# Four consecutive edges per partition, attributes twice in the record, and short lists whose next gathers precede the scatters

### What does this kernel compute?

```python
def reference(x, src, dst, edge_attr_32, edge_weight, edge_weight1, ...):
    edge_index = jnp.stack([src, dst])
    batch0 = jnp.zeros((100000,), jnp.int32)
    h = jnp.maximum(_layernorm(x, axis=-1), 0.0)
    x = x + _L0_gnn_ref(h, edge_index, L0_gnn_W3, ...)   # twice: D^-1/2 (A+I) D^-1/2 h, summed over dst, then a linear map
    h = jnp.maximum(_layernorm(x, axis=-1), 0.0)
    x = x + _L1_gnn_ref(h, src, dst, edge_weight, L1_gnn_t)   # Taylor series of expm(-t A) h; A sums w * h[dst] over src
    h = jnp.maximum(_layernorm(x, axis=-1), 0.0)
    x = x + _L2_gnn_ref(h, edge_index, edge_attr_32, L2_gnn_u, batch0, ...)   # sum, max and mean of attributes over src, MLP
    h = jnp.maximum(_layernorm(x, axis=-1), 0.0)
    x = x + _L3_gnn_ref(h, edge_index, edge_weight1, L3_gnn_W, L3_gnn_b)   # max over dst of relu([x_i, x_j - x_i] @ W.T + b)
    return x
```

### What was edited?

Partition p of a chunk holds the edges 4p to 4p+3 of it, in place of the edges p, 125+p, 250+p and 375+p, so that the tables of 64 features move in pieces of 1 KB. TensorE reads or writes every fourth column where it turns a tile, and the sort reads its broadcast keys by lanes. The record holds the attributes twice and one load brings them for the edge layer, from ScalarE's queue. The lists' loads and gathers run ahead; list 2 writes its terms to a table of its own (filled with zeros at the start), which the edge layer adds, in place of adding them to the series. Where more than 125 edges remain after list 5, the full Taylor loop takes its old place with the new layout; on these inputs it does not run.

```diff
-PAYW = HEAD + ATTR + C
+PAYW = HEAD + 2 * ATTR + C
...
-    terms = [nc.dram_tensor(f"terms{i}", [NR, TW], f32).ap() for i in range(3)]
+    terms = [nc.dram_tensor(f"terms{i}", [NR, TW], f32).ap() for i in range(4)]
     series = nc.dram_tensor("series_by_place", [NR, C], f32).ap()
 
     lists = {k: nc.dram_tensor(f"list{k}", [NR, 4], f32).ap() for k in range(2, LISTS + 2)}
 
-    tile_rows = lambda a: a.rearrange("(r e) -> r e", e=2 * P)
-    tile_major = lambda a: a.rearrange("(t p) -> p t", p=P)
-    chunk_rows = lambda a, c: a[bass.ds(c * CE, CE), :].rearrange("(u p) f -> p u f", p=P)
+    tile_rows = lambda a: a.rearrange("(r e) -> r e", e=CE)
+    chunk_rows = lambda a, c: a[bass.ds(c * CE, CE), :].rearrange("(p u) f -> p u f", u=U)
+
+    lane = lambda a, u: a.rearrange("f (p u) -> f u p", u=U)[:, u, :]
+    by_lane = lambda a: a.rearrange("p (c u) -> p u c", u=U)
...
-                ins = pe.transpose(ps[0:f, u * P:(u + 1) * P], X[:, u, 0:f], ident[0:P, 0:P])
+                ins = pe.transpose(lane(ps[0:f, 0:CE], u), X[:, u, 0:f], ident[0:P, 0:P])
...
-                ins = pe.transpose(ps[0:P, u * f:(u + 1) * f], S[0:f, u * P:(u + 1) * P], ident[0:f, 0:f])
+                ins = pe.transpose(ps[0:P, u * f:(u + 1) * f], lane(S[0:f, :], u), ident[0:f, 0:f])
...
-                    for table in (terms[0], terms[2]):
+                    for table in (terms[0], terms[2], terms[3]):
...
-                dve.scalar_tensor_tensor(out=self.eq[:, 0:(i + 1) * P], in0=self.src_b[b][:, 0:(i + 1) * P], scalar=self.khl_c[:, i, 0:1],
-                                         in1=earlier[:, (U - 1 - i) * P:], op0=ALU.is_equal, op1=ALU.mult, accum_out=self.occ[:, i:i + 1]).then_inc(self.hot_r, 1)
+                dve.scalar_tensor_tensor(out=r3(self.eq)[:, 0:i + 1, :], in0=by_lane(self.src_b[b][:, :])[:, 0:i + 1, :], scalar=self.khl_c[:, i, 0:1],
+                                         in1=r3(earlier)[:, U - 1 - i:, :], op0=ALU.is_equal, op1=ALU.mult, accum_out=self.occ[:, i:i + 1]).then_inc(self.hot_r, 1)
...
-                    ins = pe.matmul(self.sel[0:P, a, 0:HALF], self.hiT[b][:, i * P:(i + 1) * P], place[:, a * HALF:(a + 1) * HALF],
+                    ins = pe.matmul(self.sel[0:P, a, 0:HALF], lane(self.hiT[b][:, :], i), place[:, a * HALF:(a + 1) * HALF],
...
-                            ins = pe.matmul(bank[7][0:P, u * C:(u + 1) * C], ZL[b][:, u * P:(u + 1) * P], w4_sb[:, :], start=True, stop=True)
+                            ins = pe.matmul(bank[7][0:P, u * C:(u + 1) * C], lane(ZL[b][:, :], u), w4_sb[:, :], start=True, stop=True)
...
-                            sp.dma_start(r3(rec[b])[:, :, HEAD:HEAD + ATTR], chunk_rows(attr, 2 * m + k)).then_inc(rec_in[b], 16)
-                            sp.dma_start(r3(rec[b])[:, :, HEAD + ATTR:], chunk_rows(x1_own, 2 * m + k)).then_inc(rec_in[b], 16)
+                            for at in (HEAD, HEAD + ATTR):
+                                sp.dma_start(r3(rec[b])[:, :, at:at + ATTR], chunk_rows(attr, 2 * m + k)).then_inc(rec_in[b], 16)
+                            sp.dma_start(r3(rec[b])[:, :, HEAD + 2 * ATTR:], chunk_rows(x1_own, 2 * m + k)).then_inc(rec_in[b], 16)
...
-                    sp.dma_start(recs[:, :, :], pay[:, 0:RCNT].rearrange("(t p) a -> p t a", p=P)).then_inc(recs_in, 16)
+                    for u in range(U):
+                        for part in PARTS:
+                            sp.dma_start(recs[:, :, :].rearrange("p (c u) a -> p u c a", u=U)[part, u, :, :],
+                                         pay[:, 0:RCNT].rearrange("(c p u) a -> p u c a", p=P, u=U)[part, u, :, :]).then_inc(recs_in, 16)
...
-                            sp.dma_start(r3(X1[b]), chunk_rows(pay, c)[:, :, HEAD + ATTR:]).then_inc(x1_in[b], 16)
+                            sp.dma_start(r3(X1[b]), chunk_rows(pay, c)[:, :, HEAD + 2 * ATTR:]).then_inc(x1_in[b], 16)
...
-                tin, tout = terms[1 if k == 2 else 2 * (k % 2)], terms[2 * ((k + 1) % 2)]
+                tin, tout = terms[(1, 3, 0, 2)[k - 2]], terms[(3, 0, 2, 0)[k - 2]]
...
-                SENT = 16 * UL * 3
+                rows_in, ix_r, rec_used, got, m_r, mT, mk_r, s_r, l_r, s_back, t_r, l_sent, sent = (sems(nm + n) for n in (
+                    "rows_in", "indices", "rec_used", "gathered", "messages", "mT", "maskT", "scanned", "list_rows", "back", "rows", "list_sent", "sent"))
+                pl, dl, z_r = sem(nm + "indices_link"), sem(nm + "link"), sem(nm + "zero")
+                ADDED = k > 2
+                SENT = 16 * UL * (2 if ADDED else 1)
...
+                        def load(c, b, used):
+
+                            sp.wait_ge(ix_r[b], used)
+                            sp.wait_ge(rec_used[b], used)
+                            for buf, shift, w_ in ((R, 1, 4), (prv_own, 0, 1), (nxt_own, 2, 1)):
+                                sp.dma_start(buf[b][:, :, :], lin[bass.ds(c * CL + shift, CL), 0:w_]
+                                             .rearrange("(u p) f -> p u f", p=P)).then_inc(rows_in[b], 16)
+
+                        load(0, 0, 0)
                         with sp.Fori(0, pairs_of(sp)) as j:
-                            for b in range(2):
-
-                                sp.wait_ge(sent[b], j * SENT)
-                                for buf, shift, w_ in ((R, 1, 4), (prv_own, 0, 1), (nxt_own, 2, 1)):
-                                    sp.dma_start(buf[b][:, :, :], lin[bass.ds((j * 2 + b) * CL + shift, CL), 0:w_]
-                                                 .rearrange("(u p) f -> p u f", p=P)).then_inc(rows_in[b], 16)
+                            load(j * 2 + 1, 1, j)
+                            load(j * 2 + 2, 0, j + 1)
-                        with pool.Fori(0, pairs_of(pool)) as j:
-                            for b in range(2):
-                                pool.wait_ge(ix_r[b], j + 1)
-                                pool.sem_inc(pool_went_on, 1)
-                                for u in range(UL):
-                                    pool.indirect_dma_start(out=G[b][:, u * TW:(u + 1) * TW], out_offset=None, in_=tin,
...
+                        def gathers(b, n):
+
+                            pool.wait_ge(ix_r[b], n + 1)
+                            pool.wait_ge(m_r[b], n)
+                            pool.sem_inc(pool_went_on, 1)
+                            for u in range(UL):
+                                pool.indirect_dma_start(out=G[b][:, u * TW:(u + 1) * TW], out_offset=None, in_=tin,
...
+                        def scatters(b, n):
+                            pool.wait_ge(l_r[b], n + 1)
+                            pool.sem_inc(pool_went_on, 1)
+                            for u in range(UL):
+                                pool.indirect_dma_start(out=lout, out_offset=bass.IndirectOffsetOnAxis(ap=lix[b][:, u:u + 1], axis=0),
+                                                        in_=L[b][:, u, :], in_offset=None,
+                                                        bounds_check=E, oob_is_err=False).then_inc(l_sent[b], 16)
+                            pool.wait_ge(t_r[b], n + 1)
+                            pool.sem_inc(pool_went_on, 1)
+                            for u in range(UL):
+                                at = bass.IndirectOffsetOnAxis(ap=tix[b][:, u:u + 1], axis=0)
+                                pool.indirect_dma_start(out=tout, out_offset=at, in_=TR[b][:, u * TW:(u + 1) * TW],
+                                                        in_offset=None).then_inc(sent[b], 16)
+                                if ADDED:
                                     pool.indirect_dma_start(out=series, out_offset=at, in_=TR[b][:, u * TW:u * TW + C], in_offset=None,
                                                             compute_op=ALU.add).then_inc(sent[b], 16)
+
+                        gathers(0, 0)
+                        with pool.Fori(0, pairs_of(pool)) as j:
+                            gathers(1, j)
+                            scatters(0, j)
+                            gathers(0, j + 1)
+                            scatters(1, j)
...
+                        def indices(c, b, n):
+
+                            ch = Chain(dve, pl, c * KP)
+                            dve.wait_ge(rows_in[b], n * 48 + 48)
...
+                            dve.tensor_copy(gix[b][:, :], dst_).then_inc(ix_r[b], 1)
...
+                        def main(c, b, j):
+                            ch = Chain(dve, dl, c * KM)
+                            at_none = nowhere[:, b * UL:(b + 1) * UL]
+                            dve.wait_ge(l_sent[b], j * (16 * UL))
+                            dve.tensor_copy(L[b][:, :, :], R[b][:, :, :])
+                            ch.link(dve.tensor_tensor(out=tf[b][:, :], in0=R[b][:, :, 0], in1=at_none, op=ALU.subtract))
+                            dve.sem_inc(rec_used[b], 1)
+                            dve.wait_ge(got[b], j * (16 * UL) + 16 * UL)
...
+                            dve.wait_ge(sent[b], j * SENT)
```

(88 more changed lines are left out.)

132 lines of the change are left out of this document (50 added, 82 removed).

### What did one profiled run look like?

One profiled execution on the slowest core, in us unless ns is written; L12 is line 12 of the kernel. 1 busy time (PEld: TensorE's weight loads), 2 busy tenths in 40 slices (PEclk: granted clock), 3 DMA queues, 4 the chain that ended last, 5 costly groups with the idle time before them and its releaser, 6 DMA issues. The chain is left out here.

```text
span 4694.3 us, 50586 instructions
## 1 busy us (share of the span) xinstructions
PE 2673.4 (57%) x9742; PEld 1674.3 (36%) x9742; DVE 2899.6 (62%) x6730; ACT 977.8 (21%) x2625; POOL 3313.0 (71%) x2584
## 2 busy tenths in 40 slices
PE   5725778777767676628888842211455550245554
PEld 3313444444445454425565532211333330022222
DVE  8965777777779999948999941111355540144443
ACT  0002222222223333314444410000000000022221
POOL 6777888888867777728888857765145558788887
PEclk9977888888865655555555555555555555555555
DMA  6112323332345555535555521111034432211211
GB/s 176 21 35 51 63 61 63 63 63 60 65 94 125 124 125 124 125 65 106 116 113 110 114 41 14 13 13 11 3 69 83 84 77 18 28 41 41 42 40 34
DMA packets 836344, 318.55 MB, mean 68 GB/s; under 512 B 762871, under 2 KB 779105, under 8 KB 836053
## 3 DMA queue, kind: packets, MB, share of 16 engines
q1 hardware_dynamic: 674489, 240.35, 22.4%
q0 software_dynamic: 157840, 61.28, 9.8%
q10 hardware_dynamic: 3978, 16.54, 1.2%
HBM read 178.86 MB, written 144.05 MB: 69 GB/s over the span
## 5 line engine op out<-in xcount | busy, mean ns | idle before, releaser
L716 POOL DMA_INDIRECT out_rows<-l_o,l_ixe x400 | 486.0, 1215 | 286.2 <-issue 285.9
L820 PE MATMUL banks<-place,sort_hiT 125*125 125x400 f32 x800 | 404.5, 639 | 56.7 <-DVE sort_hiT L772 53.1
L695 PEld LDWEIGHTS banks<-w_sb,n_z 128*125 128x125 f32 x1600 | 315.9, 305 | 137.9 <-issue 124.9
L709 POOL DMA_INDIRECT c_g<-qs_dst_by_edge,c_ixj x200 | 273.0, 1365 | 115.4 <-issue 115.4
L703 POOL DMA_INDIRECT t_g<-h_by_edge,t_ix x200 | 250.6, 1253 | 144.1 <-ACT t_ix L1484 88.3
L2238 PE MATMUL banks<-ident,l_h 125*64 125x125 f32 x400 | 92.4, 412 | 456.1 <-DVE l_h L219 456.1
L695 PE MATMUL banks<-w_sb,n_z 128*125 128x64 f32 x1600 | 333.9, 395 | 0.0
L358 POOL DMA_INDIRECT xq<-in_x,src_i x200 | 250.2, 1251 | 99.8 <-issue 99.8
L1110 POOL DMA_INDIRECT sorted_edges<-rec,c_ixp x200 | 261.8, 1309 | 61.5 <-issue 60.9
L716 POOL DMA_INDIRECT list<-lrec,t_list_at x200 | 257.2, 1286 | 61.0 <-issue 60.7
L703 POOL DMA_INDIRECT c_words<-node_words,c_ixd x200 | 253.4, 1267 | 61.0 <-issue 61.0
(11 more groups left out here) (380 smaller groups left out, 7309.2 us busy)
## 6 DMA issues: line engine op xcount, KB each, us to landing
n_x<-in_x SPq DMA_DIRECT2D x100, 224.0 KB
n_xb<-in_x SPq DMA_DIRECT2D x100, 224.0 KB
out_rows<-n_o SPq DMA_DIRECT2D x100, 224.0 KB
sort_src<-in_src_pad SPq DMA_DIRECT2D x50, 244.1 KB
sort_hi<-hi_by_edge SPq DMA_DIRECT2D x50, 244.1 KB
terms<-zeros ACTq DMA_DIRECT2D x2, 5943.4 KB
out_rows<-l_o,l_ixe POOLq DMA_INDIRECT x400, 3.9
terms<-t_tr SPq DMA_DIRECT2D x50, 127.0 KB
```

The lines of the kernel that those rows point to most:

```text
L695: ins = pe.matmul(bank[7][0:P, (h * U + u) * C:(h * U + u + 1) * C], self.Z[h][:, tile_at(u)], w4_sb[:, :], start=False, stop=h * U + u == ...
L709: pool.indirect_dma_start(out=rows_sb[:, u * f:(u + 1) * f], out_offset=None, in_=table, in_offset=bass.IndirectOffsetOnAxis(ap=ix[:, u:u ...
L716: pool.indirect_dma_start(out=table, out_offset=bass.IndirectOffsetOnAxis(ap=ix[:, u:u + 1], axis=0), in_=rows_sb[:, u * f:(u + 1) * f], i ...
L820: ins = pe.matmul(self.sel[0:P, a, 0:HALF], self.hiT[b][:, i * P:(i + 1) * P], place[:, a * HALF:(a + 1) * HALF], start=True, stop=True)
```

### What were the times without the change?

| | |
|---|---|
| median of three runs | 4705.12 us |
| profiled execution, its span | 4696.1 us, 4694.3 us |
| VectorE, GpSimd busy | 2899.6 us (62%), 3313.0 us (71%) |
| TensorE busy, its weight loads | 2673.4 us (57%), 1674.3 us (36%) |
| ScalarE busy | 977.8 us (21%) |
| DMA | 318.55 MB in 836344 packets, 762871 of them under 512 B |

### What was predicted before the run?

It took most of the span as bound by VectorE or GpSimd, which the new edge order leaves alone, with gains in two stages no engine fills: 4705 - 10 - 147 - 20 - 85 - 8 = 4435 us, 8 times in 10 between 4350 and 4530.

### What happened to the run time?

Change in run time: -4.4%.

The changed kernel takes 4496.42 us (median of four, 4495.99 to 4499.26), against 4703.05 us for the kernel before in the same comparison: a ratio of 0.9564, 95% interval 0.9547 to 0.9580, or 207 us less. The prediction was 4435 us with 4350 to 4530. The span of the profiled execution is 4494.3 us.

What follows compares the result with a forecast made beforehand.

Steps and rivals of the forecast that it cites:

- List 2: First short list: GpSimd's issue becomes the bound, a pair of chunks falls from 61.5 to 37 us, six pairs save 147 us.
- The shorter lists: Later, shorter lists: the same overlap, less a gather too many in each, saves perhaps 20 us.
- The edge layer: Edge layer: 3.0 us less per chunk, with added load and sum 7.4 in place of 9.1 us, saves 85 us.
- The records' heads: Wait for the records' heads, 36.5 us: eight loads save about 10 us, finer list bookkeeping costs 2.
- The stages with the nodes and the first edge stage: Stages bound by VectorE or GpSimd, which the new edge order leaves alone: larger pieces save only 10 us.
- The rival with its 300 us: Three full edge stages: 16-byte steps, longer records and extra fill cost 2 us a chunk, 300 us, for 4740; slower 0.02.

### Why was the prediction right in its total, and where its steps missed?

The prediction was 4435 us, between 4350 and 4530, and 4496 us lies in that range; of the 270 us that it forecast 207 came. One of its steps, on the first edge stage, had the wrong sign.

The main cause of the 207 us is not the 1 KB pieces. It is that the loop over the short lists issues 48 transfers fewer and sends its gathers and loads ahead, and that the edge layer's attributes are asked for on ScalarE's queue, two chunks ahead. With the loop over the short lists taken back the kernel took 4656.6 us, with the edge layer's attribute loads taken back 4587.8 us, against 4496.4 us with both; with both taken back it took 4742.8 us, 35 us more than the 4707.6 of the kernel before beside it. So the loop gives 160 us, the attribute loads 91, and the rest of the change (the layout, with the doubled record and the second table that it carries) loses some 40.

**List 2: 147 us from a pair of chunks at 61.5 us made 37.** Right in size. A pair takes 36.3 us, and list 2, from its first memset to that of list 3, fell from 381.2 to 237.4 us, by 143.8. GpSimd's issue is the bound, as forecast: 24 transfers at 1.21 + 0.30 us. Keeping the additions of list 2 but not the old order gave 54.8 us a pair and 4609.7 us, so with the overlap in place the 48 dropped additions at 2.30 us are worth 113 of the loop's 160 us, and the overlap 47. That they lay on the path could be read before: GpSimd issued them one after another while VectorE waited 19 us for the next rows. The reason given for the old pace, that no engine fills this stage and a pair's steps follow each other, was the smaller part of it: the 32 transfers of an old pair, with 0.30 us between them, already fill 54.8 of its 61.5 us on GpSimd.

**The shorter lists: 20 us.** Right: 160 - 144 leaves 16.

**The edge layer: 85 us, by taking away 3.0 us of waiting in each of 50 chunks and giving some back.** The mechanism was right, the term too large: 61 us. The chunk went from 9.1 to 7.9 us, not to 7.4. The forecast counted an added load and sum in its 7.4 us a chunk, but too small. The same change makes the layer dearer first: with the attributes asked for as before, and the second table and the new layout in, the layer takes 484.7 us, not 455. The new queue takes 91 off that. With one load in place of two but still from SyncE's queue the kernel took 4571.5 us: 75 of the 91 us come from asking on another queue and two chunks ahead, which no run separated, and 16 from the single load. SyncE, which runs its issues in order, came to the attributes only after two stores that wait for the results of an earlier chunk. After the change new waits appear. The longest waits of the layer for a transfer (waits of one engine for another are longer still, but they were there before):

```profile
ACT l_ixe L2038 <- DMA out_rows<-l_o,l_ixe: 93.8, 45, 4.8
DVE l_delta L2006 <- DMA x_by_run<-l_o: 91.5, 47, 4.1
...
PE banks L2053 <- DMA l_attr<-sorted_edges: 69.7, 46, 13.0
```

VectorE's first sum of a chunk is now held for 91.5 us in all, and ScalarE's copy of the scatter indices for 93.8 us; before the change each of these two waits came to 0.2 us. VectorE's sum waits both for the three loads and for the stores of the chunk two before, so the wait cannot be put to one of them from this view. SyncE's queue is busy most of the time: in the round of issues that starts at 3499.15 us five issues take 6.55 of 7.80 us, one alone 3.48 us, where the same store took 1.57 us with the attributes asked for as before:

```profile
3501.96 3.48 SPq L1961 DMA_DIRECT2D delta_by_place<-l_delta  x1
```

VectorE is busy 21 us longer in the layer than before the change (264.05 for 242.81 us) and TensorE 20 (278.45 for 258.07), but how the 30 us that the layer lost divide between the second table, its sum, the 16-byte steps and the 1 KB pieces was not tried.

**The records' heads: 10 us saved, 2 given back.** Near: the wait for them fell by 14.1 us (36.5 to 22.4), and the second edge stage with it by 13.5. Eight loads with part of the partitions each took the place of one.

**The stages with the nodes and the first edge stage: 10 us saved.** This step failed. The second edge stage and the Taylor term together are 7 us shorter beyond the heads, about as said, but the first edge stage is 39 us longer (983.0 for 943.7; 33 to 37 longer in five kernels that share it). The prediction said that its bound, GpSimd's issue, is left alone by the new order. The bound was named rightly, and it was not left alone: a transfer there went from 1.261 to 1.324 us on average. The sort compares a chunk's keys by lanes, and reads every fourth word of the broadcast keys, 16 bytes apart. The group of instructions at 500 columns, in the middle of the stage, before and after:

```profile
L786 DVE SCALAR_TENSOR_TENSOR sort_eq<-sort_src,sort_khl,earlier 125x500 f32<-125x500 int32 x42 | 30.6, 728 | 0.0
```

```profile
L787 DVE SCALAR_TENSOR_TENSOR sort_eq<-sort_src,sort_khl,earlier 125x500 f32<-125x500 int32 x41 | 45.3, 1104 | 0.0
```

VectorE has slack here (busy 761 of 978 us), so the 0.38 us would cost nothing by themselves. But GpSimd's transfers get longer at the same moments; in the changed kernel's timeline:

```profile
813.33 1.10 DVE L787 SCALAR_TENSOR_TENSOR sort_eq<-sort_src,sort_khl,earlier 125x500 f32<-125x500 int32 x1
```

```profile
811.99 1.21 POOL L704 DMA_INDIRECT c_x<-in_x,c_ixd  x1 [0.31 <-issue]
813.51 1.96 POOL L704 DMA_INDIRECT c_words<-node_words,c_ixd  x1 [0.30 <-issue]
815.77 1.21 POOL L704 DMA_INDIRECT c_words<-node_words,c_ixd  x1 [0.30 <-issue]
```

From 600 to 1000 us, 64 of the 86 transfers that overlap the comparison take over 1.27 us, and they hold 20.1 of the 27.9 us by which all transfers there exceed 1.21 us. Before, it was 23 of 87, and 6.7 of 12.1 us. With consecutive reads put back in the new layout all transfers of that stretch exceed 1.21 us by 15.3 us, 13.2 of it beside the comparison. With the keys put in lane order in HBM, so that the comparison reads consecutive words, and nothing else changed, the stage fell to 955.3 us and the kernel to 4467.9 us, 28.6 less. That shows the strided comparison as the cause of most of the loss: 28 of the 39 us, or 22 if the shortest of the five is taken. About 12 are open; the strided weight loads remain a candidate that no run isolated.

The Trainium skill, on its page "SBUF — State Buffer" (sections "SBUF: two separate sides" and "Who interferes with whom"), says that VectorE and GpSimd share one pair of SBUF ports, that GpSimd cannot write the descriptors of its transfers while VectorE runs an instruction in a 2-port mode, and that a VectorE instruction with two inputs in SBUF, as this comparison has, contends with a GpSimd instruction that reads SBUF but not with one that only writes it. The overlaps above agree in that VectorE's work lengthens GpSimd's transfers; which port or mode is behind it no run here shows. The same page (section "Door 1: The DMA port swizzle") says that SBUF has 16-byte lines, and that each access that steps to a new line costs. The trace agrees: going from 125 to 500 columns the comparison costs (728 - 340) / 375 = 1.03 ns a column at consecutive words and (1104 - 430) / 375 = 1.80 ns at 16-byte steps (340 and 430 ns are its means at 125 columns).

**The rival with its 300 us** (strides of 16 bytes make each chunk of the three full stages 2 us slower) was right in kind in one stage of three: 0.8 us a chunk there, none in the other two. Those run their transposes at 16-byte steps as well, but neither reads keys by lanes. Stage by stage the forecast saved 270 us and the spans 200: it promised 42 us too much in the first edge stage and the stages with the nodes, 24 in the edge layer, 8 in the lists and 3 in the product loop, and 6 too little in the heads. The total, measured from the median, missed by 61 us, nearly all on one side; little of it was luck, as only the heads erred the other way.

### What carries over to other kernels?

Take a change of several parts apart before you price its headline: here the layout, with the doubled record and the second table, cut the packets by 29% and added 35 us, while the order of two loops' requests and 48 dropped transfers gave 250. Where GpSimd's issue sets the pace, count transfers and look at what VectorE runs beside them, because an instruction of VectorE that is itself off the path can still lengthen the issue. A load on an in-order queue behind a store that waits for results is as late as the result; ask for it on a queue that is ahead.

### What did the runs show of the hardware that was not expected?

TensorE's weight loads slowed down at 16-byte steps in SBUF, in a stage where the granted clock was high most of the time, while its writes to PSUM at the same step did not. In the first edge stage the load of a 125-column weight tile of the scanned sums went from 184 to 317 ns, and its products from 274 to 398 ns:

```profile
L252 PEld LDWEIGHTS banks<-ident,c_s 64*125 64x125 f32 x172 | 21.8, 184 | 75.6 <-issue 75.6
```

```profile
L254 PEld LDWEIGHTS banks<-ident,c_s 64*125 64x125 f32 x164 | 40.5, 317 | 72.2 <-issue 72.2
```

whereas the transposes of `c_h`, which since the change write every fourth column of a bank, took 270 ns before and after:

```profile
L225 PE MATMUL banks<-ident,c_h 125*64 125x125 f32 x172 | 25.4, 270 | 0.0
```

```profile
L227 PE MATMUL banks<-ident,c_h 125*64 125x125 f32 x164 | 24.2, 270 | 0.0
```

The Trainium skill's page "SBUF — State Buffer" (section "Door 1: The DMA port swizzle") says that PSUM has 8-byte lines and that any non-contiguous access pattern there slows matmuls down significantly. These transposes at 16-byte steps disagree, with 270 ns on both sides, and the measurement decides for them.

The mean granted clock of that stage was 0.82 after and 0.84 before. In the stage where it was 0.50, the lower of TensorE's two levels (1.2 GHz), the first Taylor term, the totals of its weight loads hardly moved, although some of them are strided there too: 368.6 us before and 371.1 after. Its strided load of the scanned sums took 331 ns before and 325 after (medians), about what the same kind of load takes at 16-byte steps in the first edge stage.
